# A token tower with a two-level router: the routing steps of each group of tiles gathered into fewer attention batches

**Profile.** One profiled execution on the slowest core, in us unless ns is written; L12 is line 12 of the kernel. 1 busy time (PEld: TensorE's weight loads), 2 busy tenths in 40 slices (PEclk: granted clock), 3 DMA queues, 4 the chain that ended last, 5 costly groups with the idle time before them and its releaser, 6 DMA issues.

```text
span 430.3 us, 9466 instructions
## 1 busy us (share of the span) xinstructions
PE 285.3 (66%) x2467; PEld 235.2 (55%) x2468; DVE 248.4 (58%) x858; ACT 166.6 (39%) x484; POOL 223.8 (52%) x267
## 2 busy tenths in 40 slices
PE   5976698879777323032560899899999899896000
PEld 2744466556555211021350798799989898785000
DVE  5764334434956738157810487658778787675027
ACT  1343445456364242130111365446556565452000
POOL 6032500323406727647772277777777777777700
PEclk9985689979969755555555699979999999999555
DMA  4899920000001101101435855564333333321066
GB/s 58 231 352 350 351 91 2 2 2 2 2 0 41 51 13 50 50 26 50 133 113 172 241 132 118 130 144 98 87 91 75 97 85 95 71 55 25 0 250 238
DMA packets 57977, 44.87 MB, mean 104 GB/s; under 512 B 9101, under 2 KB 53737, under 8 KB 57945
## 3 DMA queue, kind: packets, MB, share of 16 engines
q1 hardware_dynamic: 45994, 31.89, 27.4%
q0 software_dynamic: 6144, 8.56, 6.5%
q10 hardware_dynamic: 5806, 4.02, 3.0%
HBM read 30.46 MB, written 18.16 MB: 113 GB/s over the span
## 4 chain that ended last, share of the span: by engine, by line
PE 35%; POOL 19%; issue 12%; DVE 11%; SPq 9%; DMA 7%; ACT 5%; POOLq 1%; DVEq 0%; ACTq 0%
POOL dispatched_rows L504 14%; PE scores L828 5%; PE context L838 4%; PE routed L838 4%; SPq L358 4%; SPq L352 3%; POOL expert_outputs L532 3%; PE scores L671 3%; PE scores L821 3%; DVE h L1568 2%; PE projected L828 2%; PE turned L828 2%; DMA expert_outputs<-stage_area 2%; PE scores L674 2%; DVE stage_area L1264 2%
## 5 line engine op out<-in xcount | busy, mean ns | idle before, releaser
L532 POOL DMA_INDIRECT expert_outputs<-stage_area x128 | 125.8, 983 | 54.6 <-issue 30.2
L504 POOL DMA_INDIRECT dispatched_rows<-experts,pick_row x64 | 63.9, 998 | 49.8 <-DVE experts L1419 31.2
L1108 ACT ACTIVATE stage_area<-scores,stage_area 128x128 f32<-128x128 f32 x128 | 46.9, 367 | 69.2 <-PE scores L828 68.3
L828 PE MATMUL scores<-stage_area 128*128 128x128 f32 x256 | 54.5, 296 | 0.0
L821 PE MATMUL scores<-ident,stage_area 128*128 128x128 f32 x128 | 37.7, 294 | 24.9 <-DMA stage_area<-dispatched_rows 19.0
L1101 ACT COPY stage_area<-experts 128x258 f32 x128 | 50.7, 398 | 8.3 <-DVE stage_area L1529 7.3
L1525 DVE COPY stage_area<-scores 128x128 f32<-128x128 f32 x128 | 36.1, 282 | 23.9 <-PE scores L821 23.7
L828 PEld LDWEIGHTS scores<-stage_area 128*128 128x128 f32 x256 | 41.8, 204 | 0.7
L838 PE MATMUL routed<-experts,stage_area 128*128 x256 | 40.4, 282 | 0.6 <-issue 0.2
L838 PE MATMUL context<-experts,stage_area 128*128 x256 | 40.4, 282 | 0.0
L838 PEld LDWEIGHTS routed<-experts,stage_area 128*128 128x128 f32 x256 | 34.5, 195 | 1.5 <-issue 1.5
(11 more groups left out here) (242 smaller groups left out, 543.7 us busy)
## 6 DMA issues: line engine op xcount, KB each, us to landing
experts<-in_L_ffn_W_dram SPq DMA_DIRECT2D x12, 1024.0 KB, 11.8
stage_area<-dispatched_rows SPq DMA_DIRECT2D x128, 66.0 KB
experts<-expert_outputs SPq DMA_DIRECT2D x4, 1024.0 KB, 9.1
dispatched_rows<-pad_rows SPq DMA_DIRECT2D x57, 66.0 KB
experts<-in_L_ffn_W_dram ACTq DMA_DIRECT2D x2, 1024.0 KB, 7.7
expert_outputs<-stage_area POOLq DMA_INDIRECT x128, 2.3
experts<-in_L_ffn_W_dram SPq DMA_DIRECT2D x2, 896.0 KB, 11.1
dispatched_rows<-experts,pick_row POOLq DMA_INDIRECT x64, 2.3
```

Of the source, the lines that this page charges most:

```text
L504: nc.gpsimd.indirect_dma_start(x_rows, bass.IndirectOffsetOnAxis(ap=pick_row[:, c % 2, q, j:j + 1], axis=0), payload[:, c % 2, q, j, :], N ...
L532: nc.gpsimd.indirect_dma_start(y_rows, bass.IndirectOffsetOnAxis(ap=x_t[:, r, D:D + 1].bitcast(U32), axis=0), y_t[:, r, :], None, bounds_c ...
L828: nc.tensor.matmul(h_bank[k][r % 2][:, 0:128], w1[:, k, :], xT_t[:, r % 2, :], start=True, stop=True).then_inc(s(f"h_ps{k}"), 1)
L1108: nc.scalar.activation(hT_t[:, r % 2, 0, :], h_bank[0][r % 2][:, 0:128], ACT.Relu, bias=w_now[:, r % W_BUFS, FF:FF + 1]).then_inc(s("hT0"), 1)
```

**Timings so far.**

| what | us |
|---|---|
| three executions: median | 431.36 |
| lowest, highest | 430.49, 924.38 |
| the profiled execution, its time | 432.08 |
| the profiled execution, its span | 430.3 |
| TensorE matmul busy in the span | 285.3 (66%) |
| VectorE busy | 248.4 (58%) |
| GpSimd busy | 223.8 (52%) |
| ScalarE busy | 166.6 (39%) |

**Reference program.**

```python
h = _L0_tok_ref(x, ...)                       # token + position + 2-d grid embedding, layer norm
h = h + _L0_attn_ref(_layernorm(h), ...)      # 8 heads, softmax, W_o, residual, layer norm
h = h + _L0_ffn_ref(_layernorm(h), ...)       # mixture of 64 experts
```

```python
logits1 = xt @ g1                             # 8 groups: top 2, softmax over the two
logits2 = jnp.einsum('td,gde->tge', xt, g2)   # 8 experts in each group: top 2, softmax over the two
h = relu(einsum('td,gedh->tgeh', xt, W1) + b1)
y = einsum('tgeh,gehd->tged', h, W2) + b2
out = sum over groups and experts of y, weighted by both softmaxes
```

**Patch.**

- The router's calendar has three steps. With M the group's batch of moments (7, 11, 15, 19 as before): M+1 hidden, its moments, the turned rows and their copy; M+2 logits, both picks, `gaps`, and three tiles of `hidden_normed`; M+3 the fourth tile, ranks, pair weights, first rows and places. LATEST goes from B+11 to B+8.
- The router multiplies h as it is, not the normalised rows. In exchange the gate weights are centred once, by a product of `g12` with identity minus 1/D in batch 4 (`centred_weights`, `centred_copy`), and the gap between best and second is multiplied by the row's 1/deviation before the exponential, one more operation on 36 columns.
- `hidden` of the groups 0 and 1 moves from GpSimd to ScalarE (normalisation) and VectorE (the rest); `BY_POOL` goes.
- On ScalarE `gaps` stands ahead of `hidden_normed`, and the guesses stand ahead of the exponentials of their batch.
- On GpSimd the input of tiles 4 to 7 is made before h of tiles 8 to 15 is scaled and shifted. VectorE's last `hidden_polished` goes from batch 2 to batch 3.
- Three semaphores (of b2, eps and the token table's zeros) are merged into others.

```diff
-    LATEST = B + 11
+    LATEST = B + 8
     MOMENTS_AT = (7, 11, 15, 19)
-    HIDDEN_AT = (8, 12, 16, 20)
-    BY_POOL = (0, 1)
...
-        ROWS, FIRST, SECOND, RANKS, PLACES = 2, 3, 4, 5, 6
+        LN, ROWS, LOGITS, SENT, SECOND, RANKS = 1, 1, 2, 2, 2, 3
+        CENTRED_AT = 4
...
+            nc.gpsimd.tensor_scalar(centering, ident[:], 1.0 / D, None, ALU.subtract).then_inc(s("router_consts"), 1)
...
+            scaled_in(1)
             for b in range(CH, 2 * CH):
                 normed_in(b)
+            scaled_in(2)
+            scaled_in(3)
             add_beta(0)
-            for b in range(2 * CH, 3 * CH):
+            for b in range(2 * CH, B):
                 normed_in(b)
-            add_beta(1)
-            hidden(0)
-            for b in range(3 * CH, B):
-                normed_in(b)
+                if b == 3 * CH - 1:
+                    add_beta(1)
             add_beta(2)
             add_beta(3)
-            hidden(1)
...
+                pe.wait_ge(s("h1_here"), c + 1)
                 for q in range(ROUTED[c]):
-                    pe.wait_ge(s("xf"), FROM[c] + q + 1)
-                    ins = nc.tensor.transpose(RB[:, 128 * q:128 * q + 128], payload[:, c % 2, q, 0, 0:D], ident[:])
+                    ins = nc.tensor.transpose(RB[:, 128 * q:128 * q + 128], h[:, FROM[c] + q, :], ident[:])
...
+                nc.tensor.matmul(RB[:, 0:NR * E], centering, g12[:], start=True, stop=True).then_inc(s("wT"), 1)
...
+                if n == 0:
+                    input_guess(*IN_GROUPS[1], 1, "h0")
+                for c in due(n, 0):
+                    first_guess(c, 0)
                 if n < B:
                     exps(n, 0)
                     exps(n, 1)
...
                 for c in due(n, 0):
+                    attention_normed(c)
+                for c in due(n, ROWS):
+                    xfT_copy(c)
+                for c in due(n, LN):
                     first_guess(c, 1)
-                    hidden_normed(c, 0, 2)
                 for c in due(n, SECOND):
                     gaps(c)
+                for c in due(n, SENT):
+                    hidden_normed(c, 0, 3)
+                for c in due(n, SENT + 1):
+                    hidden_normed(c, 3, ROUTED[c])
...
+                if k == 1:
+                    ge(dve, "xf", FROM[c])
...
-                V.tensor_tensor(pairs_of(1, c), by_row(top[1]), by_row(top[0]), ALU.subtract).then_inc(s("top_gap"), 1)
+                route.then(V.tensor_tensor(top[1][:, 0:n], top[1][:, 0:n], top[0][:, 0:n], ALU.subtract))
+                dve.wait_ge(s("h1_moments"), c + 1)
+                V.tensor_tensor(pairs_of(1, c), by_row(top[1]),
+                                rstd_of[:, 1, 0:m].unsqueeze(2).broadcast_to([P, m, NR]), ALU.mult
+                                ).then_inc(s("top_gap"), 1)
...
                 for c in due(n, RANKS):
                     pair_weights(c)
                     first_rows(c)
-                for c in due(n, PLACES):
+                for c in due(n, 0):
+                    polished(c, 0, "y_moments")
+                for c in due(n, RANKS):
                     placing(c)
-                for c in due(n, FIRST):
+                for c in due(n, LN):
+                    hidden(c)
+                    hidden_moments(c)
+                for c in due(n, LOGITS):
+                    polished(c, 1, "h1_moments")
                     first_picks(c)
                 for c in due(n, SECOND):
                     second_best(c)
                     second_picks(c)
```

90 lines of the change are left out of this document (35 added, 55 removed).

**After the run.** New time over old: 0.908, so faster.

Four executions of the changed kernel took 391.42 us in the median (390.52 to 392.35); the kernel before, beside them, 431.53 (of four, one of 924.38 among them). The ratio is 0.908 (95%: 0.904 to 0.912), so the change is faster by about 40 us. The profiled execution lasted 392.35 us over a span of 390.6. A later series of the same kernel gave a ratio of 0.907 (0.903 to 0.912). Medians are over all executions; ratios leave out the slow ones, which took over 1.5% more than the fastest of their kernel.

What follows compares the result with a forecast made beforehand. Each group's dispatch was taken to wait for the previous landing. Start-up −6.0, attention −2.2, batch 15 to group 2's dispatch −32.0 and tiles' start 0 gave −40.1: from 432.08 to 392.0 us, range 382 to 408.

Steps and rivals of the forecast that it cites:

- What bounds the kernel: Router's dispatch stage: each group's dispatch waits for the previous landing through ScalarE's order; gaps of some 8 us.
- Start-up, −6.0: Batches 1 and 2: earlier guess and tile inputs remove two waits; −6.0 us, between −3 and −8.5.
- Attention, −2.2: Batches 7 to 14 with the router folded in: two fours of 27.15 and 26.7 us, −2.2 us in sum.
- The third batch: A group's batch with polish and both picks, where attention stands still: 9.7 us.
- Batch 15 to group 2's places, 22.7: From batch 15's start to the end of group 2's places: 22.7 us, neither landing waited for; ends 20 and 28.
- The tie: Group 3's places, due at 167.6 us, against the end of group 2's sixteen dispatches at 168.1.
- Dispatches, 42.6: Groups 2 and 3 dispatched back to back take 42.6 us as before, landed at 190.4 instead of 230.44.
- The tiles' start, 0: Start of the expert tiles: 0 us, between −2 and +3; weight copy ready at 196.7, wanted at 198.7.
- The stretched attention: Rival: third batches leave TensorE at 1.2 GHz, about eight batches cost 1.5 us more each; 407 us, chance 0.12.
- the slow tiles: Rival: the loop of 128 tiles runs at 1.2 GHz, 2.1 us a tile; 501 us if it lasts, chance 0.03.
- the unbroken loop: Rival: group 0 stays late, ScalarE still waits for a landing, one 8 us gap stays; 416 us, chance 0.07.
- The chain of group 3 deciding: Rival: GpSimd still waits between groups 2 and 3, chain 25 instead of 19.9 us; 402 us, chance 0.08.

Runs made afterwards that it cites:

- the repeat: The changed kernel run once more, unchanged, in a later series: 390.43 us in the median, ratio 0.907 (0.903 to 0.912).
- the four-step: Changed kernel with ranks, pair weights and places one batch later (RANKS = 4, LATEST = B+9): 395.94 us, ratio 0.924 (0.920 to 0.928).

**Why the prediction came out as it did, and where it did not.**

The forecast for the profiled execution was 392.0 us, and it took 392.35; the median is 391.42. The agreement of the sum is better than that of its terms, so part of it is luck.

*What bounds the kernel.* That each group's dispatch waits for the landing of the one before it held: with the rows out of the way the gap ahead of group 2 vanished in the old calendar, and from batch 15 to group 1's dispatch 5.6 us went. The gap of 7.55 us that stayed ahead of group 1 there does not speak against it, since the attention ahead of it had become 6.2 us longer.

*Start-up, −6.0.* This term was too small: it was −8.2 at batch 7, and −9.2 on the whole time when done alone. The two waits went as said (38.88 instead of 42.26 for batch 1's turn). What the sum left out is the batch behind them, 5.22 instead of 7.15 us, at full clock instead of 0.53 and 0.78. I had allowed −8.5 "if the clock stays up". Of the −8.2, 0.9 us were there at the first batch's turn in this profile (31.59), but not in the repeat, where that turn comes at 32.62 (before 32.52) and batch 7 starts at 68.98 all the same: they belong to one execution, and the gain at batch 7 does not hang on them.

*Attention, −2.2.* It was −3.1. The fours were 26.16 and 26.80 us, forecast 27.15 and 26.7. The step that failed is the one by which part of the gain comes from `hidden` leaving GpSimd. Undone in the new calendar, that changed nothing; done alone in the old one, the attention was 3.9 us shorter, but the batch with the slow product that the prediction named gave only 0.1 of them, and no change of the whole time could be told. The third batch, forecast 9.7 us, took 9.26 and 9.23.

*Batch 15 to group 2's places, 22.7.* It was 24.5 in the profile (to 146.40) and 22.3 in the repeat (to 143.78). The work was counted right; of the surplus of 2.2 between the two executions, batch 15 holds 2.0, at a clock of 0.50 in the one and mostly 1.00 in the other.

*The tie.* Group 3's places stood at 166.4 and GpSimd could take them at 167.1: 0.7 us of slack where 0.5 had been forecast. Its chain from batch 19 (146.30) took 20.1 us against 19.9.

*Dispatches, 42.6.* From 146.67 to the last start at 187.41 it is 40.7, before 40.1. Group 0 started at 98.62 and not at 102, since batch 11 was 3 us sooner; it matters little, as 6 us of delay there cost 1 us at most.

*The tiles' start, 0, with ScalarE's pads "hidden with 2 us to spare".* This step failed, and not by the pads: they ended at 193.24, forecast 193.2. TensorE wanted the weight copy not at 198.7 but at 195.7, since the first rows landed in 2.5 instead of 5.6 us, as the pads also held back the late weights. So it waited 1.7 us. That this cost next to nothing has a reason that the prediction did not have: the loop is paced by GpSimd's scatters, and the fourth of them stands behind the fourth tile's rows, which SP issued behind the first late weights and which took 7.3 us. The slow landing had moved from the first tile to the fourth (in the repeat to the third, issued at 191.54 and turned at 198.37). From the last dispatch to the end it was 203.2 us, before 202.3: 1.2 more to the fourth scatter and 0.3 less behind it. The loop itself was read at 1.25 us a tile from a window of 30 us; scatter by scatter it is 1.29, in both kernels.

In sum the start-up gave 2.2 us more than forecast and the attention 0.9; batch 15 to group 2's dispatch took 2.0 back and the stretch behind it 1.6.

*The rivals.* The stretched attention, the slow tiles and the unbroken loop are excluded by the timeline. The chain of group 3 deciding came nearest: 0.7 us of slack.

What stays open is the split of the stage's 30 us. ScalarE's order alone gave 7 to 15 us in the old calendar, and one batch between the four-step and the three-step calendar is worth 4.5. The rest, some 11 to 18 us, belongs to the steps before that one taken together (rows turned from h and not from the payload, picks in one batch), if the parts add up at all, and was not taken apart.

**What to carry to other kernels.**

Ask of every wait on an engine's queue what stands behind it: a write that waits for a transfer's landing costs nothing behind the next group's work, and a loop ahead of it. When a gap stays after its cause was taken away, look at what ends it now, and measure from the last common point: here the gap ahead of group 1 stayed at 7.55 us, while the way to it from batch 15 got 5.6 us shorter and the way to batch 15 longer. When a cover is priced in single microseconds, check what the covering work itself held back, since taking it away may let something loose. And before a wait is priced at all, find the engine that paces what follows: over the kernels here TensorE's first product moved by 4 us, and GpSimd's fourth scatter did not follow it.

**What the runs showed of the hardware.**

The first rows of the tiles took 5.1 to 5.9 us from issue to TensorE's turn in the six profiles where the late weights' transfers had been issued 1.25 us ahead of them, and 2.2 to 2.6 us in the five where these came later or at the same moment (0.28 us ahead); with the weights held back altogether they took 3.5 and 3.7, which that does not explain.

Back to back, most of GpSimd's indirect transfers started 1.27 us apart for the dispatches (0.96 of work) and 1.29 apart for the scatters (0.98), with 0.30 us between two, whether VectorE was busy beside them or not.

One program was granted 0.90 of TensorE's clock from 120 to 130 us in one execution and 0.50 in another. In the five microseconds ahead it was the other way, 0.53 and 0.72, so the slow spell did not vanish in the faster one: it had come some 2 us sooner, and was over at 122 us where it lasted past 130 in the other. One attention batch took 5.3 or 7.3 us by it. In both the spell follows a wait of TensorE for the picks at the end of the third batch (2.13 us in the faster one, 2.17 in the slower); what moved and stretched it stays open. The Trainium skill, "TensorE: Matmul & The Clock Gate", section "What's actually happening", says that the clock follows TensorE's recent activity. The rows agree so far, that the spell comes behind that wait.
